# Issuing the part stores of an attention's rotated chunks from GpSimd instead of SyncE

**Trace summary.** The page is one execution under the profiler, slowest core; times in us unless marked ns, Lnnn a source line. Parts: engine busy times, 40 slices in busy tenths (PEclk is TensorE's granted clock), DMA queues, the critical chain, the costliest instruction groups (busy, mean ns, idle before and its releaser), DMA issues. The chain is left out here.

```text
span 3073.5 us, 38009 instructions
## 1 busy us (share of the span) xinstructions
PE 2386.6 (78%) x11549; PEld 1601.1 (52%) x11550; DVE 1557.5 (51%) x2180; ACT 1268.8 (41%) x2058; POOL 1001.2 (33%) x731
## 2 busy tenths in 40 slices
PE   5777666644999962788988889854439999999996
PEld 2222222533999951323323333253329999999996
DVE  6999999533555544355656657344312222222221
ACT  4666663223555521455546465412213232323232
POOL 3788886120000022413122030007503333333332
PEclk7999998655999985889989899955559999999998
DMA  5022020378655633322212131047977777777644
GB/s 195 15 103 81 29 110 0 112 279 310 224 207 190 227 111 113 114 60 91 76 58 86 43 100 45 11 175 248 374 277 204 188 202 176 186 191 186 145 76 106
DMA packets 198075, 439.73 MB, mean 143 GB/s; under 512 B 24790, under 2 KB 62690, under 8 KB 191768
## 3 DMA queue, kind: packets, MB, share of 16 engines
q1 hardware_dynamic: 166104, 367.27, 35.0%
q0 software_dynamic: 31872, 71.26, 10.8%
HBM read 288.46 MB, written 154.09 MB: 144 GB/s over the span
## 5 line engine op out<-in xcount | busy, mean ns | idle before, releaser
L2007 PE MATMUL PS<-W,xh 128*128 x1792 | 456.3, 327 | 17.6 <-SPq L1950 17.6
L1652 DVE TENSOR_REDUCE mx<-PS 128x1 f32<-128x512 f32 x512 | 341.8, 687 | 223.0 <-PE PS L1460 221.8
L1579 ACT ACTIVATE PT<-PS 128x512 f32<-128x512 f32 x512 | 296.9, 596 | 287.1 <-PE PS L1469 284.4
L361 PE MATMUL PS<-hC,ident 128*128 128x512 f32 x512 | 272.4, 661 | 140.4 <-DVE hC L580 140.4
L1966 POOL DMA_INDIRECT Y<-ob,slots x112 | 177.1, 1582 | 460.7 <-ACT ob L2076 356.2
L2007 PEld LDWEIGHTS PS<-W,xh 128*128 128x128 f32 x1792 | 314.3, 188 | 18.0 <-issue 18.0
L254 POOL TENSOR_TENSOR dB<-Bt,du 128x1024 f32<-128x1024 f32 x128 | 300.3, 2360 | 67.9 <-DVE PS L573 66.1
L573 DVE TENSOR_TENSOR_SCAN PS<-PS,dB 128x1024 f32<-128x1024 f32 x128 | 293.8, 2295 | 27.6 <-ACT PS L486 13.2
L2007 PE MATMUL PS<-W,xl 128*128 x896 | 287.6, 321 | 0.0
L361 PEld LDWEIGHTS PS<-hC,ident 128*128 128x128 f32 x512 | 94.7, 202 | 303.9 <-DVE hC L580 224.0
L2076 ACT ACTIVATE ob<-PS,slots 128x512 f32<-128x512 f32 x112 | 77.2, 689 | 413.9 <-PE PS L2018 213.7
(11 more groups left out here) (300 smaller groups left out, 4878.1 us busy)
## 6 DMA issues: line engine op xcount, KB each, us to landing
WX<-turnedt SPq DMA_DIRECT2D x16, 4352.0 KB, 15.2
W<-WX SPq DMA_DIRECT2D x272, 256.0 KB
w<-in_L_ffn_w_dram SPq DMA_DIRECT2D x64, 1024.0 KB, 7.5
HK<-parts SPq DMA_DIRECT2D x192, 128.0 KB, 1.8
kqT<-HK SPq DMA_DIRECT2D x128, 192.0 KB
Bt<-BCD SPq DMA_DIRECT2D x16, 1024.0 KB, 6.5
Ct<-BCD SPq DMA_DIRECT2D x16, 1024.0 KB, 4.4
rawdt<-in_L_ffn_w_down_dram SPq DMA_DIRECT2D x16, 704.0 KB, 17.9
```

What stands on the lines that cost most here:

```text
L361: last = pe.matmul(PS[:, YB, :], ident[:, :], hC[:, g % 2, j, :], start=False, stop=(r % CB == CB - 1 and j == NP2 - 1))
L1579: act.activation(a.PT[:, n % PSLOT, t, :], PS[:, 2 + u % 3, :], ACT.Exp, scale=float(HD) ** -0.5).then_inc(s.P, 1)
L1652: dve.tensor_reduce(mx[:, g % 2, t, n % GH:n % GH + 1], PS[:, u % 2, :], AX.X, ALU.max).then_inc(s.mx, 1)
L2007: last = pe.matmul(PS[:, 1 + 2 * (u % 2) + x, 0:F1], a[:, u % 2, c, :], weight(slot, at + (x * DC + c) * F1, F1), start=(c == 0 and n == 0 ...
```

**Timings so far.**

| what | value |
|---|---|
| time, median of three (lowest to highest) | 3073.12 us (3071.4 to 3073.18) |
| the profiled execution: own time / span | 3075.09 / 3073.5 us |
| TensorE busy | 2386.6 us, 78% of the span |
| VectorE / ScalarE / GpSimd busy | 1557.5 / 1268.8 / 1001.2 us |
| mean granted TensorE clock | 0.868 |
| stores of parts | 192 from SyncE, 128 KB each, 1.8 us to landing |

**Computes.**

```python
q = (x @ Wq).reshape(b, n, 32, 16)
k, v = jnp.split(ctx @ Wkv, 2, axis=-1)      # both to (b, ctx_n, 32, 16)
q = apply_axial_rope(q, pos_map)             # x1*cos - x2*sin, x1*sin + x2*cos
k = apply_axial_rope(k, ctx_pos_map)
logits = jnp.einsum('bqhd,bkhd->bhqk', q, k) * scale
w = jax.nn.softmax(logits, axis=-1)
attn = jnp.einsum('bhqk,bkhd->bqhd', w, v).reshape(b, n, 512)
return attn @ Wout + bout                    # 4 batches, 512 rows, 32 heads
```

**Modification.** The function that stores the parts of a chunk moves from SyncE's program to GpSimd's and is called at the end of each chunk's work; the slots for stores go from SyncE's program. Waits, addresses and sizes of the stores are the same.

```diff
-    def store_slot(c):
-        step = next(st for st in plan for what in plan[st] if what[0] == "y" and what[1] == c and last_piece(what))
-        return (step + 12 + 3) // 4
-
     @block.sync
     def _(sp):
-        stores = {}
-        for c in range(NY * B):
-            stores.setdefault(store_slot(c), []).append(c)
...
-        def store_parts(c):
-            b, (x, j) = c // NY, CHUNKS[c % NY]
-            sp.wait_ge(s.pl, c + 1)
-            if c >= 1:
-                sp.wait_ge(s.st, 96 * c)
-            for r, part in enumerate((0, 0, 0, 1, 1, 2) if x else (0, 1, 2, 0, 1, 0)):
-                sp.dma_start(k.HK[b, j].rearrange("r h i t -> (r h i) t")[r * P:(r + 1) * P, x * S:(x + 1) * S], parts[:, c % 2, part, :]).then_inc(s.st, 16)
...
-            for c in stores.get(n, ()):
-                store_parts(c)
             if 0 <= n + KS - 1 < HEADS:
                 load_head(n + KS - 1)
 
     @block.gpsimd
     def _(pool):
+        def store_parts(c):
+            b, (x, j) = c // NY, CHUNKS[c % NY]
+            pool.wait_ge(s.pl, c + 1)
+            if c >= 1:
+                pool.wait_ge(s.st, 96 * c)
+            for r, part in enumerate((0, 0, 0, 1, 1, 2) if x else (0, 1, 2, 0, 1, 0)):
+                pool.dma_start(k.HK[b, j].rearrange("r h i t -> (r h i) t")[r * P:(r + 1) * P, x * S:(x + 1) * S], parts[:, c % 2, part, :]).then_inc(s.st, 16)
+
         for c in range(NY * B):
...
             pool.tensor_tensor(parts[:, c % 2, 2, :], y, parts[:, c % 2, 1, :], ALU.subtract).then_inc(s.pl, 1)
+            store_parts(c)
```

**Effect.** The edit cost 1.3% of the run time.

The kernel with the change takes 3110.74 us (3108.44 to 3119.46), the kernel before 3073.12 us: the ratio is 1.0129, 95% interval 1.0109 to 1.0149. It is 37.6 us slower, inside the range of 3080 to 3120 us, and 16 us slower than the 3095 us forecast.

The account below looks back on a forecast made before the run. The prediction took GpSimd's delayed rotations, holding ScalarE and through it TensorE in attention, as the cost: +16 us first batch, +8 us later batches, -2 us for SyncE, 3073 + 22 = 3095 us, between 3080 and 3120 us.

Parts of the forecast that it names:

- GpSimd's order passes the cost to ScalarE: Attention stage: delay between GpSimd's last subtraction and the next chunk's rotation holds ScalarE's high-part copy and, through its copies, TensorE.
- The cost of the issues: On GpSimd behind each chunk's last subtraction: six store issues at about 0.73 us each, 4.4 us for each chunk.
- The first batch: No heads to compute, GpSimd is the chain: cycle 10.8 us, last high-part copy 18 to 20 us later, +16 us.
- The batches with heads running: Later batches: ScalarE about 2 us late in the tight case, three logit banks cover most; +8 us for three batches.
- the tight case: With heads running, rotated tile ready at 1413.45 us, its copy at 1415.84 us: 2.4 us of room.
- What SyncE gains: SyncE, free of its store waits, sends row maxima and head loads sooner: 2 us taken off.
- The path to a faster kernel: Issues hardly hold GpSimd up, earlier head loads start first heads sooner: about 3066 us; faster by over 0.2%, chance 0.09.

**Why the prediction was right, and where its size was off.**

The change makes the kernel slower by 37.6 us (3073.12 to 3110.74 us) because GpSimd is held for 3.24 us by six issues, and 0.30 us by a wait for its own subtraction, between one chunk's last subtraction and the next chunk's rotation. ScalarE makes its copies in a fixed order, waits for the rotated tile, and lets TensorE wait. Two runs show it. With the stores left on SyncE and GpSimd given 3.28 us of idle work in that place the kernel took 3116.59 us, at least as slow as the change. With all stores on GpSimd but issued behind the next chunk's rotation it took 3086.13 us.

The forecast was 3095 us, and the time fell inside its range, which reached up to 3120 us. The path was right. The sum was 16 us short, in the term for the stretch with heads running.

- **GpSimd's order passes the cost to ScalarE.** The prediction named this path, and the traces show it: ScalarE's waits for the rotated tile went from 23.6 us in 9 waits to 74.7 us in 20.
- **The cost of the issues.** They were put at 4.4 us for a chunk, after another transfer's 0.727 us each. They took 0.54 us each, 3.24 us for six. That other transfer has 512 KB for 128 KB here; the prediction took its price whole, and left out the 0.30 us that GpSimd waits for its own subtraction: 3.54 us in all. The high price hid a part of the miss, which was luck: with 3.54 us the prediction's own steps would give some 13 us for the first batch and 5 us for the others, about 3089 us (an estimate from its terms). The Trainium skill (DMA: Bandwidth & Descriptors, SWDGE vs HWDGE vs iDMA) says that for a transfer issued from GpSimd "a Q7 core runs C++ to compute the descriptor bytes"; the trace agrees in that the engine is busy for these 0.54 us and starts nothing else, while SyncE issues the same store in 0.447 us on a sequencer of its own.
- **The first batch.** It was put at +16 us, from a cycle of 10.8 us for 6.35 us. The cycle was 9.95 us. The last high-part copy, put 18 to 20 us later, came 18.6 us later (1295.83 for 1277.18 us), and the first exponential 14.4 us. With the first batch's stores back on SyncE it started at 1290.0 us, before the change at 1290.7 us: this term was right in place and near in size.
- **The batches with heads running: the term that was mis-sized.** The prediction took 2.4 us as the room between the rotated tile and its copy in the tight case, added 8 us for three batches, and let three logit banks soak up the rest. The delay grew by 22.5 us there, from 14.4 us at the first exponential to 36.9 us at the last. 2.4 us was one chunk of eight. In the kernel before, by the ends of the rotation and the starts of the copy, the room for chunks 0 to 7 of the second batch is 7.0, 0.0, 4.6, 6.7, 2.4, 6.5, 0.7 and 1.2 us: the keys' second chunk, projected five steps behind the first, has none, and chunks 6 and 7 little. With none, the full 3.6 us arrive. And the banks of the logits don't help, as the copy of the row maxima stands behind the waiting one in ScalarE's order, and TensorE needs the bank that it frees: its waits for that copy rose from 10.1 to 21.6 us, and those for the bank of the projections from 24.5 to 29.6 us. With only the stores of chunk 0 of the three later batches back on SyncE the first of these fell to 10.1 us again, and the last exponential came 11.5 us earlier; the kernel took 3103.4 us. The other half of the 22.5 us was not tested chunk by chunk; it went too when the issues stood behind the rotation.
- **What SyncE gains.** It was put at 2 us. TensorE's waits for moved row maxima while heads run fell from 4.1 to 2.0 us, so there is little, as forecast.
- **The path to a faster kernel** asked for issues that hardly hold GpSimd up. They take a third of a chunk's cycle in the first batch (3.24 of 9.95 us), and of the chunks behind the first only one had any room there before, 0.4 us, so it didn't come about.

TensorE's clock has a small part at most. Its mean granted clock was 0.868 before, 0.864 with the change and 0.863 in the kernel that issued late and lost only 12 us; between the first and the last exponential TensorE was busy for 584.9 us with the change and 582.0 us before, 2.9 of the 22.5 us. In the run with idle work on GpSimd it was busy for 595.1 us there, at a granted clock of 0.91 for 0.93, so some 13 us of that run's loss are slower matmuls and its time is no measure of the waits alone.

What stays open is what happens behind attention. There the delay shrinks by 3.6 us with the change (36.9 to 33.3 us in the span) and grows by 2.9 us with only the stores of chunk 0 put back (25.4 to 28.3 us), so end times say what a part of the stores is worth only to a few microseconds.

**What to carry to other kernels.**

Before work is put on an engine that is idle for most of a stage, find the consumer of its next result and read the room between that result and its use for every piece of a period, not for one: the pieces with the smallest room, 0.0 us here, pay first and in full, and one piece with 2.4 us does not show it. If the work has no hurry itself, put it behind the result that someone waits for: the same issues then cost nothing while heads ran. Buffers ahead of a late engine protect only what waits on those buffers; another copy behind the late one in the same in-order engine can hold the producer on a different bank.

**What the runs showed of the hardware.**

- A store of 128 KB issued from GpSimd held that engine for 0.54 us (192 issues, 540 to 591 ns), and six followed each other without a gap, 3.24 us. It landed 2.2 us after its issue; from SyncE it was 1.8 us. The Trainium skill (Perfetto Trace Analysis, DMA Instruction — SWDGE (GPSIMD)) says that the profiler's end for such an instruction is when the descriptors are made and not when the data has moved; the 0.54 us against 2.2 us agree.
- To the engines that wait for GpSimd it made little difference what it did: 3.28 us of subtractions on unused tiles made the first exponential 14.0 us late, and 3.24 us of issues behind a wait of 0.30 us made it 14.4 us late. The kernels took 3116.59 and 3110.74 us; the first had the lower granted clock with heads running, 0.91 for 0.93.
- GpSimd waited 0.30 us for its own subtraction's semaphore ahead of the first issue of each chunk, 9.5 us in 32 waits; behind the next rotation that wait was met already (0.3 us in one wait).
